# Ids of the small tables shown by TensorE in a PSUM bank, and a DLRM interaction kernel's MLP on one bank

**Trace summary.** How to read it: one execution, slowest core, us unless ns; L and a number is a source line. 1 busy time by engine, 2 the same in 40 slices (tenths; PEclk the granted TensorE clock), 3 DMA queues, 4 the chain that set the end, 5 groups by cost and what they waited for, 6 DMA issues and landing times.

```text
span 410.4 us, 9788 instructions
## 1 busy us (share of the span) xinstructions
PE 347.7 (85%) x4060; PEld 323.5 (79%) x4060; DVE 217.0 (53%) x446; ACT 158.3 (39%) x282; POOL 282.7 (69%) x284
## 2 busy tenths in 40 slices
PE   0197796987899799979999699999999879957877
PEld 0197696977889699879989699799989778956765
DVE  0397686776527573567437473477447651631110
ACT  2246343433335252443425252354335322552323
POOL 5787777777777777777777777777777777770000
PEclk9998986998999899998999699999999989995889
DMA  4997495456314752476334562356244721241300
GB/s 108 261 258 154 122 209 143 89 135 143 80 47 120 134 130 65 76 139 138 86 63 113 139 126 58 74 136 155 71 77 111 165 75 53 88 103 38 66 7 0
DMA packets 52867, 44.66 MB, mean 109 GB/s; under 512 B 33420, under 2 KB 44948, under 8 KB 52824
## 3 DMA queue, kind: packets, MB, share of 16 engines
q0 software_dynamic: 8832, 18.11, 16.7%
q1 hardware_dynamic: 34408, 16.76, 16.6%
q10 hardware_dynamic: 9584, 9.18, 12.8%
HBM read 38.04 MB, written 5.98 MB: 107 GB/s over the span
## 4 chain that ended last, share of the span: by engine, by line
PE 56%; POOL 24%; issue 10%; DMA 4%; ACT 3%; DVE 2%; POOLq 0%; ACTq 0%; DVEq 0%
POOL rows L459 24%; PE ps_hot L496 22%; PE ps_gram L516 11%; PE ps_mlp L541 10%; PE ps_mlp L547 6%; PE ps_turn L482 5%; DMA rows<-in_tbl,idx 3%; PE ps_mlp L551 2%; DVE x_lo L733 1%; ACT x_hi L570 1%; DMA idx<-in_ids 1%; PE ps_turn L541 1%; ACT x L570 1%; POOLq L201 0%; ACT y L570 0%
## 5 line engine op out<-in xcount | busy, mean ns | idle before, releaser
L459 POOL DMA_INDIRECT rows<-in_tbl,idx x276 | 281.8, 1021 | 86.8 <-issue 81.4
L706 DVE TENSOR_SCALAR onehot<-ids_b,row_no 125x512 fp32r<-125x512 int32 (+1 forms) x326 | 143.6, 484 | 85.7 <-PE ps_hot L496 84.8
L496 PE MATMUL ps_hot<-onehot,tab_hi 125*128 125x256 f32 x588 | 167.9, 316 | 24.5 <-DVE onehot L706 24.5
L496 PE MATMUL ps_hot<-onehot,tab_lo 125*128 125x256 f32 x588 | 156.7, 297 | 0.0
L496 PEld LDWEIGHTS ps_hot<-onehot,tab_hi 125*128 125x128 f32 x588 | 121.5, 207 | 30.4 <-issue 14.5
L496 PEld LDWEIGHTS ps_hot<-onehot,tab_lo 125*128 125x128 f32 x588 | 121.8, 207 | 0.2
L516 PE MATMUL ps_gram<-x 128*54 128x54 f32 x2048 | 62.5, 221 | 13.8 <-issue 9.4
L516 PEld LDWEIGHTS ps_gram<-x 128*54 128x54 f32 x2048 | 58.4, 137 | 18.6 <-issue 11.3
L346 DVE COPY cells<-ps_gram 54x432 f32<-54x432 f32 x64 | 39.0, 611 | 52.4 <-PE ps_gram L516 43.2
L482 PE MATMUL ps_turn<-ident,rows 128*128 128x128 f32 x292 | 47.5, 286 | 16.3 <-DMA rows<-in_tbl,idx 13.3
L570 ACT ACTIVATE x<-ps_hot 128x256 f32<-128x256 f32 (+2 forms) x54 | 33.6, 673 | 60.8 <-PE ps_hot L496 57.5
(11 more groups left out here) (40 smaller groups left out, 126.2 us busy)
## 6 DMA issues: line engine op xcount, KB each, us to landing
ids_b<-in_ids_t ACTq DMA_DIRECT2D x31, 256.0 KB
gram_scratch<-cells SPq DMA_DIRECT2D x64, 91.1 KB
rows<-in_tbl,idx POOLq DMA_INDIRECT x276, 2.5
pairs<-gram_scratch SPq DMA_DIRECT2D x96, 26.0 KB
x<-in_tbl SPq DMA_DIRECT2D x3, 448.0 KB
ids_b<-in_ids_t ACTq DMA_DIRECT2D x8, 128.0 KB
rows<-in_r_dense_output SPq DMA_DIRECT2D x16, 64.0 KB
w<-in_tbl SPq DMA_DIRECT2D x2, 448.0 KB
```

The costliest lines, as they stand in the source:

```text
L459: pool.indirect_dma_start(rows[:, t % 2, row_slot[f], :], None, tables[f - 1], bass.IndirectOffsetOnAxis(ap=idx[:, t, f - 1:f], axis=0)).t ...
L496: last = nc.tensor.matmul(ps_hot[unit % 2][:, j, :], tab[0:VP, s, :], onehot[0:VP, n % OH_BUFS, j, :], start=(s == 0 and part == 0 and j = ...
L706: nc.vector.tensor_scalar(onehot[0:VP, n % OH_BUFS, 0:many, :], ids_b[0:VP, unit % IDS_BUFS, 0:many, :], row_no[UNIT_STEPS[u]][0:VP, s:s + ...
```

**Old kernel.**

- time, median of 3 runs (lowest, highest): 411.3 us (410.13, 412.61)
- profiled execution: time, span: 412.26 us, 410.4 us
- mean granted TensorE clock: 0.938 of full speed
- TensorE matmuls, busy: 347.7 us (85%)
- VectorE, busy: 217.0 us (53%)
- ScalarE, busy: 158.3 us (39%)
- GpSimd, busy: 282.7 us (69%)
- chain that ended last: TensorE, GpSimd, issue, DMA: 56%, 24%, 10%, 4%
- moved by DMA: 44.66 MB, of it 9.18 MB in the queue of the broadcast ids

**Reference program.**

```python
e = jnp.stack([tbl_0[ids[:, 0]], ..., tbl_25[ids[:, 25]]], axis=1)
combined = jnp.concatenate([dense_output[:, None, :], e], axis=1)     # (2048, 27, 128)
interactions = jnp.einsum('bfd,bgd->bfg', combined, combined)
iu, ju = jnp.triu_indices(27, k=1)
z = jnp.concatenate([dense_output, interactions[:, iu, ju]], axis=1)
h = jnp.concatenate([z, dense_output], axis=1)
h = jnp.maximum(h @ W_top1 + b_top1, 0.0)     # 607 -> 512
h = jnp.maximum(h @ W_top2 + b_top2, 0.0)     # 512 -> 256
y = h @ W_top3                                # 256 -> 1
```

**Modification.** The ids of the nine hot tables come in once, by five DMAs, as 72 rows of 256 (table by chunk), and are converted to float. Before a unit's first compare TensorE multiplies them by a matrix that picks one row and repeats it for all 128 partitions; the ids then lie in a PSUM bank (`ps_ids`), and VectorE's compares read them there. That matmul stands in the plan three steps ahead of the unit's first step and waits until all compares of the unit before are done. The bank comes from the MLP, which keeps one bank (the last two chunks take turns with `ps_ids`). In the MLP two items of lookup now stand behind each of its seven groups, 14 in all where there were 4, and 4 instead of 8 ahead of it.

```diff
--- before.py
+++ after.py
@@ -18,7 +18,6 @@
 SLOTS = 3
 OH_BUFS = 4
 HOT_AHEAD = 3
-IDS_BUFS = 3
 
 
 UNITS = [(20,), (12, 13), (16, 17), (5, 10), (3, 4)]
@@ -148,11 +147,15 @@
             return [("mlp", c, 2, m, k) for m in range(M2) for k in range(M1)]
         return [("mlp", c, 3, 0, k) for k in range(M2)]
 
+    def mlp_groups(c):
+        return ([[("mlp", c, 1, m, k) for k in slices] for m in range(M1)]
+                + [[("mlp", c, 2, m, k) for k in range(M1)] for m in range(M2)] + [mlp(c, 3)])
+
     MLP_GROUPS = M1 + M2 + 1
     EARLY = UNIT_STEPS[0]
 
 
-    BEHIND, WITH_TURNS, AHEAD_OF_MLP, IN_MLP = 10, 4, 8, 4
+    BEHIND, WITH_TURNS, AHEAD_OF_MLP, IN_MLP = 10, 4, 4, 14
 
     plan = []
     for c in range(CHUNKS - 1):
@@ -171,8 +174,10 @@
         in_mlp, ahead = ahead[:IN_MLP], ahead[IN_MLP:]
         plan += behind + spread(turns(2 * c + 1), with_turns)
         if c:
-            plan += before_mlp[:4] + [("split_high", c - 1)] + before_mlp[4:6] + [("split_low", c - 1)] + before_mlp[6:]
-            plan += mlp(c - 1, 1) + in_mlp[:2] + mlp(c - 1, 2) + in_mlp[2:] + mlp(c - 1, 3)
+            plan += [("split_high", c - 1)] + before_mlp[:2] + [("split_low", c - 1)] + before_mlp[2:]
+
+            for n, group in enumerate(mlp_groups(c - 1)):
+                plan += group + in_mlp[2 * n:2 * n + 2]
         else:
             plan += [("w1", k) for k in slices] + before_mlp + in_mlp
         plan += ahead + grams(2 * c + 1) + [("dense_split", c)]
@@ -185,6 +190,14 @@
     plan += [("last_split", k) for k in slices]
     plan += [("mlp", c, 1, m, k) for k in slices for m in range(M1)] + mlp(c, 2) + mlp(c, 3)
 
+
+    shown_at = {}
+    for c, u in unit_list:
+        n = hot_number[c, u, 0]
+        shown_at[hot_steps[max(n - HOT_AHEAD, 0)]] = ("ids", c, u)
+    plan = [each for item in plan for each in
+            ([shown_at[item[1:]]] if item[0] == "hot" and item[1:] in shown_at else []) + [item]]
+
     def slice_rows(k):
         return P if k == KD else KR
 
@@ -214,7 +227,9 @@
         tab_hi = {t: sb(f"tab_hi{t}", [P, steps_of[t], D], F32R) for t in hot}
         tab_lo = {t: sb(f"tab_lo{t}", [P, steps_of[t], D], F32R) for t in hot}
         onehot = sb("onehot", [P, OH_BUFS, 2, CHUNK], F32R)
-        ids_b = sb("ids_b", [P, IDS_BUFS, 2, CHUNK], I32)
+        ids_i = sb("ids_i", [len(hot) * CHUNKS, CHUNK], I32)
+        ids_f = sb("ids_f", [len(hot) * CHUNKS, CHUNK], F32R)
+        pick = sb("pick", [P, P], F32R)
         sizes = sorted(set(UNIT_STEPS))
         row_no_i = {n: sb(f"row_no_i{n}", [P, n], I32) for n in sizes}
         row_no = {n: sb(f"row_no{n}", [P, n], F32) for n in sizes}
@@ -250,14 +265,17 @@
         ps_turn = [psum(f"ps_turn{n}", [P, 4, P]) for n in range(2)]
         ps_hot = [psum(f"ps_hot{n}", [P, 2, CHUNK]) for n in range(2)]
         ps_gram = [psum(f"ps_gram{n}", [P, 512]) for n in range(2)]
-        ps_mlp = [psum(f"ps_mlp{n}", [P, 512]) for n in range(2)]
+        ps_mlp = psum("ps_mlp", [P, 512])
+        ps_ids = psum("ps_ids", [P, 2, CHUNK])
 
         const_ready = sem("const_ready")
         row_no_ready = sem("row_no_ready")
         idx_in = [sem(f"idx_in{n}") for n in range(3)]
         dense_up = [sem(f"dense_up{n}") for n in range(2)]
         gathers = [[sem(f"gathers{n}_{q}") for q in range(len(FIRST_GROUPS))] for n in range(2)]
-        ids_up = [sem(f"ids_up{n}") for n in range(IDS_BUFS)]
+        ids_up = sem("ids_up")
+        ids_ready = sem("ids_ready")
+        ids_shown = sem("ids_shown")
         table_up = [sem(f"table_up{t}") for t in hot]
         hi_ready = sem("hi_ready")
         lo_ready = sem("lo_ready")
@@ -327,16 +345,10 @@
 
             if c == CHUNKS - 1 and layer == 1 and m >= 2:
                 return ps_turn[m % 2][:].rearrange("p f b -> p (f b)")[:, 0:CHUNK]
-            return ps_mlp[(MLP_GROUPS * c + group_index(layer, m)) % 2][:, 0:CHUNK]
-
-        def load_ids(eng, n):
-            c, u = unit_list[n]
-            if n >= IDS_BUFS:
-                eng.wait_ge(hot_ready, unit_end(*unit_list[n - IDS_BUFS]))
-            many, step = len(UNITS[u]), UNITS[u][-1] - UNITS[u][0] or 1
-            eng.dma_start(ids_b[:, n % IDS_BUFS, 0:many, :],
-                          ids_t[UNITS[u][0]:UNITS[u][-1] + 1:step, c * CHUNK:(c + 1) * CHUNK].partition_broadcast(P)).then_inc(
-                              ids_up[n % IDS_BUFS], 16)
+
+            if c >= CHUNKS - 2 and (MLP_GROUPS * c + group_index(layer, m)) % 2:
+                return ps_ids[:, 0, :]
+            return ps_mlp[:, 0:CHUNK]
 
         per_slice = len(lines) // KP
 
@@ -482,6 +494,18 @@
                     last = nc.tensor.transpose(ps_turn[n % 2][:, j, :], rows[:, t % 2, row_slot[f], :], ident[:])
                 last.then_inc(turn_ready, 1)
 
+            def show_ids(c, u):
+                if (c, u) == unit_list[0]:
+                    pe.wait_ge(ids_ready, 2)
+                else:
+
+                    pe.wait_ge(hot_ready, hot_number[c, u, 0])
+                for j, t in enumerate(UNITS[u]):
+                    at = hot.index(t) * CHUNKS + c
+                    last = nc.tensor.matmul(ps_ids[:, j, :], pick[0:len(hot) * CHUNKS, at:at + 1].to_broadcast([len(hot) * CHUNKS, P]),
+                                            ids_f[:], start=True, stop=True)
+                last.then_inc(ids_shown, 1)
+
             def hot_step(c, u, s):
                 n, unit = hot_number[c, u, s], units_to(c, u)
                 if s == 0 and unit >= 2:
@@ -522,13 +546,17 @@
                 n = MLP_GROUPS * c + g
                 last_chunk = c == CHUNKS - 1
                 ps = mlp_bank(c, layer, m)
-                if k == (KD if layer == 1 else 0) and n >= 2:
-                    if not (last_chunk and layer == 1):
+                if k == (KD if layer == 1 else 0) and n >= 1:
+
+                    if last_chunk and layer == 1:
+                        if m < 2:
+                            pe.wait_ge(mlp_out, MLP_GROUPS * c)
+                        else:
+                            pe.wait_ge(turn_out, turns_to(NT) - turns_by_dve(NT))
+                    elif n <= MLP_GROUPS * (CHUNKS - 2):
+                        pe.wait_ge(mlp_out, n)
+                    else:
                         pe.wait_ge(mlp_out, n - 1)
-                    elif m < 2:
-                        pe.wait_ge(mlp_out, MLP_GROUPS * c)
-                    else:
-                        pe.wait_ge(turn_out, turns_to(NT) - turns_by_dve(NT))
                 if layer == 1:
                     if m == 0 and k == KD:
                         pe.wait_ge(dense_ready, c + 1)
@@ -557,6 +585,8 @@
             for kind, *what in plan:
                 if kind == "turn":
                     turn_group(*what)
+                elif kind == "ids":
+                    show_ids(*what)
                 elif kind == "hot":
                     hot_step(*what)
                 elif kind == "gram":
@@ -598,8 +628,6 @@
                         last = copy(looked_up_to(c, u, slot(TILES * c + tl)),
                                     of[:, :, tl * P:(tl + 1) * P].rearrange("d f b -> d b f"))
                 last.then_inc(look_out, 1)
-                if unit + IDS_BUFS < len(unit_list):
-                    load_ids(nc.scalar, unit + IDS_BUFS)
 
             def take_gram(t, kb):
                 if t < 2 and kb == 0:
@@ -656,8 +684,11 @@
                                 ps[0:1, :].rearrange("o (k s i) -> o k s i", k=TILES, s=4))
                 last.then_inc(mlp_out, 1)
 
-            for n in range(IDS_BUFS):
-                load_ids(nc.scalar, n)
+            for u, unit in enumerate(UNITS):
+                step = unit[-1] - unit[0] or 1
+                at = sum(len(each) for each in UNITS[:u]) * CHUNKS
+                nc.scalar.dma_start(ids_i[at:at + len(unit) * CHUNKS, :],
+                                    ids_t[unit[0]:unit[-1] + 1:step, :].rearrange("t (c b) -> t c b", c=CHUNKS)).then_inc(ids_up, 16)
             for n in range(len(UNITS[0]) + len(UNITS[1])):
                 high_part(n)
             for kind, *what in plan:
@@ -699,11 +730,11 @@
                     for t in UNITS[u + 1 if n else 0]:
                         low_part(hot.index(t))
                 if s == 0:
-                    dve.wait_ge(ids_up[unit % IDS_BUFS], 16 * (unit // IDS_BUFS + 1))
+                    dve.wait_ge(ids_shown, unit + 1)
                 if n >= OH_BUFS:
                     dve.wait_ge(hot_used, n - OH_BUFS + 1)
                 many = len(UNITS[u])
-                nc.vector.tensor_scalar(onehot[0:VP, n % OH_BUFS, 0:many, :], ids_b[0:VP, unit % IDS_BUFS, 0:many, :],
+                nc.vector.tensor_scalar(onehot[0:VP, n % OH_BUFS, 0:many, :], ps_ids[0:VP, 0:many, :],
                                         row_no[UNIT_STEPS[u]][0:VP, s:s + 1], None, ALU.is_equal).then_inc(hot_ready, 1)
 
             def take_gram(t, kb):
@@ -749,6 +780,9 @@
             dve.wait_ge(const_ready, CONSTS)
```

(3 more changed lines are left out.)

**Estimate beforehand.** Gathers set the end, TensorE carrying the chain between about 104 and 325 us. Costs of 3.5 us a chunk, some 17 us over five chunks, less 8 us of waiting and a guessed 4 us, left 5 us: 416 us, between 404 and 427.

**Outcome.** The kernel now needs 5.5% more time.

The changed kernel takes 434.35 us in the median of four runs (431.55 to 436.2); the kernel before took 411.08 us beside it. The ratio is 1.0551, 95% interval 1.0509 to 1.0592: 23.3 us slower.

What follows compares the result with a forecast made beforehand.

Steps and rivals of the forecast that it cites:

- the handover of the one bank between units: Lookups, ids bank passing from unit to unit: a guessed 0.5 us a chunk, part of 3.5 us a chunk.
- the slower compares: Long runs of lookups at VectorE's pace: compares from PSUM add 0.17 us a step, 1.9 us a chunk.
- five chunks only: The five chunks in which TensorE leads: 3.5 us a chunk there was to cost some 17 us.
- The two terms: Lookups in each chunk: slower compares at 1.9 us and the bank's handover at 0.5 us, added up.
- The matmuls: TensorE: 70 added matmuls of 256 columns at 0.12 us each, 8.4 us in all, 1.1 us a chunk.
- The way to the other side: Gathers each lose 0.03 us, 8 us in all; slower compares hide under the MLP; 403 us. Faster had chance 0.28.
- The 8 us of slack: Late in the run TensorE waits 8.0 us for gathered rows, so slowing it is free up to about that.
- a guess of 4 us: Taken off for compares under the MLP, shorter pauses ahead of it and 9 MB less of DMA traffic.

**Why the prediction was wrong.**

**The main cause.** The kernel became slower because one PSUM bank holds the ids of one unit at a time, so that TensorE may not show the next unit's ids until VectorE has made the last compare of the unit before, and because the compares, now read from PSUM, make that wait longer (29.9 us in all; 17.0 us with compares out of SBUF). With that one wait taken away (the ids written into a bank that no compare reads), and shows, VectorE's wait for them and slow compares all kept (on fixed ids), the kernel took 401.54 us instead of 434.35 us, a ratio to the kernel before of 0.9759 instead of 1.0551. TensorE gives up the three steps of lookups by which VectorE ran ahead: it stops in front of them until the last of them has been made, and VectorE then stops for 0.59 us until the ids are shown. All that follows in TensorE's list stands behind that stop, transposes too, so GpSimd's gathers come to wait as well, 32.7 us in all (2.1 us without the wait). Of the 36.4 us between the two profiled executions, 12.6 us are lost before the first matmul of an MLP (it starts at 113.85 instead of 101.26 us), the rest nearly all in the five chunks that follow, 50.4 instead of 45.6 us in one of them.

**The direction was right, the size was not.** Forecast were 416 us, at most 427; measured were 434.35 us.

**The step that failed** was "I guess 0.5 us for the handover of the one bank between units", a chunk, added to the slower compares as a term of its own and charged to five chunks only. With slow compares it is 4.8 us a chunk, and it is lost ahead of those five chunks too. No working stood behind the guess; 0.5 us is about VectorE's pause at one handover. It left out that TensorE works through one list in order, so that a wait three steps ahead also holds back what stands behind it, and that VectorE's list is in order too: the last compare of a unit may stand behind a copy that VectorE makes for something else, and TensorE then waits for that as well (2.1 us in one place where transposes and lookups alternate).

**The two terms cannot be priced apart.** The slower compares, put at 1.9 us a chunk, cost nothing by themselves: with the ids shown only once the kernel took 397.61 us with compares out of PSUM and 405.31 us with compares out of SBUF. The handovers cost little with fast compares: with compares out of SBUF and all shows and waits kept it took 407.13 us. Together they took 434.35 us. One reason is on record: out of SBUF the compares slow the gathers, and TensorE would have waited for gathered rows anyway (with compares out of SBUF 25.7 us if the ids are shown once, and 3.3 us if every show and wait is kept). That compares get slower was right, and more than forecast: 745 ns instead of 512 ns, where a copy of 512 elements out of PSUM (687 ns) was taken as the measure. VectorE had the time (with the ids shown once and compares out of PSUM it was busy for 279.5 us of 395.1 us). What took up the slower compares, the three steps of lead or the lookups between the groups of the MLP, was not tried apart.

**The matmuls**, put at 8.4 us, cost 1.6 us by the medians (399.18 us with the matmuls back and nobody waiting, 397.61 us with the ids shown once) and 0.5 us by the ratios to the kernel before, since the two ran on different chips. Neither is clear of noise.

**The way to the other side**, on which the kernel gets faster because its gathers do, was described rightly in one half. It put 0.03 us a gather on broadcasts and compares together and came to 403 us. The gathers gained 0.06 us each, and the compares out of SBUF were what slowed them, not the broadcasts: with compares out of SBUF a gather took 1016 and 1021 ns in the two kernels with broadcasts and 1017 and 1021 ns in the two without. Without the wait for the bank the kernel took 401.54 us; that this comes close to the 403 us is in part luck, since the gain of a gather was twice the one assumed. The page "SBUF — State Buffer" of the Trainium skill, section "Who interferes with whom", says that a VectorE instruction in a 2-port mode and GpSimd keep each other out of a shared pair of ports, whichever comes second waiting for the whole instruction. The traces agree in direction: the mean of a gather falls by 64 ns while its median stays at about 945 ns, and it is fewer of them that take long. Of 276 gathers 68 to 80 took over 1 us in the four kernels with compares out of SBUF, nearly all of these while a compare ran, and 10 to 20 in the four with compares out of PSUM. No run here shows the ports themselves.

**The 8 us of slack** that TensorE had late in the run, waiting for gathered rows, are used up as forecast: in the kernel after it no longer waits there for them. Of the 32.8 us for the wait, 23.3 us are left against the kernel before, because without the wait the change would have gained 9.5 us. **The new order of work**, for which part of a guess of 4 us stood, moved nothing that can be told apart from zero: put alone into the kernel before it gave a ratio of 0.9965 (0.9925 to 1.0005). There the gathers may have hidden a gain.

**What to carry to other kernels.**

A buffer that only one unit of work can hold turns two engines that run side by side into two that take turns, and the cost is not the pause at the handover but the lead that is lost and all the work that stands behind the wait in each engine's own list. It shows in a profile as a pair of waits, A for B and B for A (here 29.9 and 25.8 us). The pair alone does not give the cost: with compares out of SBUF it was 17.0 and 30.0 us, and the kernel took 407.13 us, since TensorE would else have waited for something else. When a producer has to wait for the last reader, see what else stands ahead of that reader in its engine's program.

**What the runs showed of the hardware.**

VectorE's compare against a row number took 512 ns for 512 elements from SBUF and 745 ns from PSUM. The compares of 256 elements (busy us, mean ns of one; before, then after) give the pace:

```profile
L706 DVE TENSOR_SCALAR onehot<-ids_b,row_no 125x256 fp32r<-125x256 int32 x64 | 20.3, 368 | 0.5
```
```profile
L737 DVE TENSOR_SCALAR onehot<-ps_ids,row_no 125x256 fp32r<-125x256 f32 x64 | 28.1, 478 | 4.1 <-PE ps_ids L505 3.3 <-PE ps_hot L520 0.5
```

The next 256 elements cost 144 ns from SBUF and 267 ns from PSUM. The page "VectorE: DVE Perf Modes" of the Trainium skill, section "Why PSUM operands drop a tier", says that an fp32 operand in PSUM gets one element a cycle, since the double rate needs two read ports of SBUF; the two paces agree with that in direction. Yet the slower compare was the better one for the whole kernel once no bank had to be waited for (397.61 against 405.31 us): indirect gathers took 957 to 975 ns on average beside compares out of PSUM and 1016 to 1021 ns beside compares out of SBUF, over eight kernels, four of each. Whether 9 MB of ids were broadcast made no difference among the four with SBUF. The ids in SBUF were int32 and those in PSUM float, and no run tells the place from the type.
